# Three-stage decoder layer on eight cores: the first weight transfer moved ahead of 31 semaphore increments, and twelve idle identity products on TensorE

### What does this kernel compute?

```python
q = hidden_states @ Wq
f = hidden_states @ Wf
i = hidden_states @ Wi
q = q * sigmoid(q)
k = 1.0 - sigmoid(f)
g = log_sigmoid(f)
# v = i, 8 heads of 32
o = _gla_scan(q * scale, k, v, g)   # S = exp(g) * S + k v^T ; o = q S
o = o * rsqrt(mean(o * o) + 1e-5) * g_weight
return o @ Wo
...
x = _layernorm(x + linear_attention(x))
x = _layernorm(x + cross_attention(x, ctx_1024))
x = _layernorm(x + experts(x))      # 8 experts, the best 2 for each token
```

### What does the change do?

The transfer of Wf is issued directly after that of x, ahead of the 31 increments; Wq and Wi stay behind them. On TensorE a helper `idle_products` multiplies the identity by itself into bank 2 of the PSUM tile `ps`, a bank that the Wq products later overwrite from the start; eight such products (128 columns each) stand ahead of the first element's transposes and four between the transposes and the Wf products. Nothing that is stored depends on them.

```diff
--- before.py
+++ after.py
@@ -250,14 +250,15 @@
 
         @block.sync
         def _(sp):
+            def load_weights(n, w):
+                sp.dma_start(W[names[n]][:], w.rearrange("(k p) n -> p k n", p=P)).then_inc(loaded_w[n], 16)
+
             sp.dma_start(x_in[:], element(xr, 0)).then_inc(x_loaded, 16)
+            load_weights(0, wf)
             for s in counted:
                 sp.sem_inc(s, 1)
-            def load_weights(n, w):
-                sp.dma_start(W[names[n]][:], w.rearrange("(k p) n -> p k n", p=P)).then_inc(loaded_w[n], 16)
-
-            for n, w in enumerate([wf, wq, wi]):
-                load_weights(n, w)
+            load_weights(1, wq)
+            load_weights(2, wi)
             following.load_first_values(sp, contexts)
             sp.wait_ge(xT_ps, 2)
             sp.dma_start(x_in[:], element(xr, 1)).then_inc(x_loaded, 16)
@@ -377,6 +378,11 @@
                         mm = nc.tensor.transpose(grp[:, i, kt * T + tt * P:kt * T + tt * P + P],
                                                  contexts[:, b, tt, kt * P:kt * P + P], ident[:])
                 mm.then_inc(contexts_ps, 1)
+
+            def idle_products(count):
+
+                for _ in range(count):
+                    nc.tensor.matmul(ps[:, 2, 0:P], ident[:], ident[:], start=True, stop=True, skip_group_check=True)
 
             def unit(i):
                 following.unit_product(i, unit_bank(i), contexts_T).then_inc(units_ps, 1)
@@ -553,7 +559,9 @@
                                       c == 0, c == KT - 1)
                 mm.then_inc(y_ps, 1)
 
+            idle_products(8)
             transposed(0)
+            idle_products(4)
             project(0, 1, "wf", f_ps, a_made)
             project(0, 2, "wq", q_ps, q_made)
             values(0)
```

### What does the profiler show before the change?

The page is one execution under the profiler, slowest core; times in us unless marked ns, Lnnn a source line. Parts: engine busy times, 40 slices in busy tenths (PEclk is TensorE's granted clock), DMA queues, the critical chain, the costliest instruction groups (busy, mean ns, idle before and its releaser), DMA issues.

```text
span 449.8 us, 9562 instructions; the slowest of 8 cores (437.1 to 449.8 us)
## 1 busy us (share of the span) xinstructions
PE 380.8 (85%) x3350; PEld 308.7 (69%) x3350; DVE 297.6 (66%) x794; ACT 208.6 (46%) x587; POOL 161.4 (36%) x271
## 2 busy tenths in 40 slices
PE   5898988998989999999999999778697398999800
PEld 4576766766876788778877878547486397999700
DVE  0999897986577964877968696984774054322254
ACT  3434444454479864766556663740232233444203
POOL 4210202010026423333464146645545436654302
PEclk9989999998999999999999999999989799999965
DMA  6992070613004702030211009595212202521052
GB/s 189 310 270 95 25 259 2 200 61 93 3 1 131 156 14 95 0 95 3 93 50 49 1 3 300 157 242 198 79 38 72 74 16 73 165 71 46 2 187 93
DMA packets 34926, 45.07 MB, mean 100 GB/s; under 512 B 7389, under 2 KB 29152, under 8 KB 33984
## 3 DMA queue, kind: packets, MB, share of 16 engines
q1 hardware_dynamic: 31904, 37.09, 27.6%
q0 software_dynamic: 2976, 7.38, 5.1%
HBM read 30.79 MB, written 14.58 MB: 101 GB/s over the span
## 4 chain that ended last, share of the span: by engine, by line
PE 62%; DVE 18%; ACT 7%; issue 4%; another core or an unknown queue 4%; DMA 2%; POOL 1%; ACTq 0%; DVEq 0%; SPq 0%; POOLq 0%
PE g_ps L68 11%; PE e_yps L68 8%; PE e_hps L68 6%; PE c_score L1356 4%; PE c_ring L61 4%; PE c_ring L1370 4%; PE c_ring L63 4%; PE c_ring L62 4%; PE c_ring L1386 4%; PE g_grp L444 3%; ACT g_diagonal L617 2%; DVE c_top L1593 2%; DVE c_PT L1588 1%; DVE c_stats L1604 1%
## 5 line engine op out<-in xcount | busy, mean ns | idle before, releaser
L1273 POOL TENSOR_SCALAR c_E<-c_E,c_recip 128x256 f32<-128x256 f32 x128 | 60.3, 489 | 78.8 <-DVE c_recip L1599 78.8
L1529 ACT ACTIVATE c_E<-c_score,c_bias 128x256 f32<-128x256 f32 x128 | 58.9, 482 | 2.6 <-DVE c_bias L1595 2.6
L68 PE MATMUL e_yps<-e_w,e_hT 128*128 x184 | 46.8, 401 | 8.1 <-ACT e_hT L2250 8.1
L68 PE MATMUL e_hps<-e_xbT,e_w_of_block 128*128 128x128 f32 x368 | 45.4, 276 | 0.7 <-DVE e_w_of_block L2295 0.4
L2250 ACT ACTIVATE e_hT<-e_hps,e_b_cols 128x128 f32<-128x128 f32 x92 | 26.2, 369 | 42.4 <-PE e_hps L68 24.2
L68 PEld LDWEIGHTS e_hps<-e_xbT,e_w_of_block 128*128 128x128 f32 x368 | 43.1, 192 | 1.6 <-issue 1.5
L68 PEld LDWEIGHTS e_yps<-e_w,e_hT 128*128 128x128 f32 x184 | 35.2, 201 | 13.1 <-issue 8.6
L2306 DVE TENSOR_TENSOR e_y_sb<-e_yps,e_b_rows 128x256 f32<-128x256 f32 x23 | 9.8, 425 | 50.8 <-PE e_yps L68 42.0
L1593 DVE TENSOR_REDUCE c_top<-c_score 128x4 f32<-128x1024 f32 x32 | 39.0, 1218 | 4.0 <-PE c_score L1356 3.9
L1370 PE MATMUL c_ring<-s_ident,c_E 128*128 128x128 f32 x256 | 36.2, 279 | 6.3 <-POOL c_E L1273 3.4
L1370 PEld LDWEIGHTS c_ring<-s_ident,c_E 128*128 128x128 f32 x256 | 27.8, 142 | 15.5 <-issue 8.7
(11 more groups left out here) (264 smaller groups left out, 980.5 us busy)
## 6 DMA issues: line engine op xcount, KB each, us to landing
e_w<-in_L_ffn_w_dram SPq DMA_DIRECT2D x16, 512.0 KB, 11.9
cross_values<-g_staged SPq DMA_DIRECT2D x3, 1024.0 KB, 4.7
dispatched_rows<-s_unfilled SPq DMA_DIRECT2D x1, 3036.0 KB, 20.4
c_V<-cross_values SPq DMA_DIRECT2D x2, 1024.0 KB
e_share<-expert_shares SPq DMA_DIRECT2D x8, 256.0 KB, 4.1
g_x_in<-in_x_dram SPq DMA_DIRECT2D x4, 256.0 KB, 7.3
g_contexts<-in_ctx_dram SPq DMA_DIRECT2D x4, 256.0 KB, 6.6
c_w_values<-in_L_xattn_w_kv_dram SPq DMA_DIRECT2D x2, 512.0 KB, 7.1
```

The costliest lines, as they stand in the source:

```text
L68: return nc.tensor.matmul(out, w, m, start=first, stop=last, skip_group_check=True)
L1273: ins = nc.gpsimd.tensor_scalar(e, e, recip[:, p % 4, j, tt:tt + 1], 1.0, ALU.mult, ALU.mult)
L1529: ins = nc.scalar.activation(E[:, p % 4, j, tt, :], score[:, 2 * (p % 2) + j, tt, :], ACT.Exp, bias=bias[:, p % 4, j, tt:tt + 1], scale=SCALE,
```

### How fast was the old version?

| what | value |
| --- | --- |
| time of 3 runs, median (lowest to highest) | 455.01 us (453.65 to 460.71) |
| profiled execution: its own time | 451.48 us |
| profiled execution: span of the slowest core, core 1 | 449.8 us |
| spans of the eight cores | 437.1 to 449.8 us |
| TensorE (PE) busy over the span | 380.8 us, 85% |
| VectorE (DVE) busy | 297.6 us, 66% |
| ScalarE (ACT) busy | 208.6 us, 46% |
| GpSimd (POOL) busy | 161.4 us, 36% |
| granted TensorE clock, core 1, mean | 0.959 |
| granted TensorE clock, 0 to 20 us / 21.5 to 30 us / 30 to 60 us | 1.00 / 0.80 / 1.00 |
| DMA share (16 engines), 6.4 to 10.1 us / 10.1 to 13.6 us | 0.94 / 1.09 |

### What was predicted before the run?

One starting chain (x, transposes, copy, late Wf, slow-clock Wf products) bounds the kernel; 0.8 plus 0.9 to 1.7 us brings gates 1.7 to 2.5 earlier, about 2 of 455 remain: 452.8 us, range 448.5 to 456.5.

### Did it help?

The kernel now needs 3.3% more time.

| | before | with the change |
| --- | --- | --- |
| median (lowest to highest), 5 runs each | 455.01 us (450.73 to 460.71) | 469.73 us (467.09 to 470.31) |
| ratio | | 1.033, 95% interval 1.029 to 1.037 |
| profiled execution: own time, span | 451.48 us, 449.8 us | 467.09 us, 465.3 us |

The change measured 3.3% slower: about 15 us, where a gain of 2 had been forecast. The ratio is taken over four of the change's five executions, without the one in which the cores of one die took over 1% longer than those of the other. Of the five times of the kernel before, three are those of the page before, and two (450.73 and 456.26 us) came in with the change's. The page of the kernel after, slowest core (core 5): span, busy time, the span in 40 slices.

A forecast was written before the change was run, and what follows sets the result against it.

The forecast's parts named there:

- The strongest way to the other side: Whole kernel: earlier phase makes TensorE's clock fall longer or on more cores, ending at 457 us; over 2% slower: 0.02.
- What an identity product costs: TensorE before the Wf products: a 128-column product takes 0.23 to 0.27 us; transposes lose nothing or a few tenths.
- Wf lands early: Kernel start: Wf, issued 1.9 us earlier, lands near 4.5 to 5 us; its products begin near 5.6, 0.8 us earlier.
- The clock rises earlier: Wf products on TensorE: mostly at 2.4 GHz, taking 1.9 to 2.7 us instead of 3.64, gaining 0.9 to 1.7 us.
- VectorE's chain carries it on, and the loads give some back: After the gates: VectorE carries the 1.7 to 2.5 us onward; full DMA engines return some; about 2 us remain.

### Why was the prediction wrong?

**The main cause of the measured outcome.** The 15 us are a loss of TensorE's clock, not of work. In the profiled execution of the change the granted clock of six cores fell to 0.81 of full speed at 11 to 12 us and stayed there for 160 us. In that stretch core 5 completed 285 matmul instructions in 30 us instead of 353. On one and the same chip such a fall made a core of the unchanged kernel 17.0 to 18.7 us longer, which is the size of what was measured (469.7 against 455.0 us). A pair of cores (0 and 1, 2 and 3, 4 and 5, 6 and 7) is called fallen where both of its cores had a mean granted clock of 0.906 or less. Three of the four pairs had fallen in the profiled execution of the change, and 16 of 20 over its five executions. The kernel before had no 0.81 in its profiled execution and no time above 461 us in its five. Were every microsecond of the stretch TensorE's, 160 us at 0.81 would cost 30 us (an estimate: 160 x 0.19). With Wf's transfer moved and no identity product, a core that fell was 18.8 us behind its neighbour, which did not fall, at the same instruction after the stretch. So somewhat over half of it gets through, and the waits for other engines take up the rest.

**The change is not shown to bring that fall, and on two other chips it did not cost anything.** On a first chip the unchanged kernel itself took 469 to 474 us in six of seven executions. With Wf's transfer moved and no identity product at all, three of six executions were there too, with a 0.81 stretch of the same length in the trace. With the twelve products alone it was all six executions, 470.47 us beside 470.19 for the kernel before. On a second chip the whole change took 452.77 us beside 452.97 for the kernel before, ratio 0.9989 (0.9954 to 1.0025). On a third it took 451.70 beside 453.61, ratio 0.9979 (0.9934 to 1.0025). The fallen pairs of cores:

| | with the eight products ahead | without them |
| --- | --- | --- |
| first chip | 13 of 40 | 15 of 68 (before alone 8 of 28) |
| second chip | 4 of 52 | 5 of 144 |
| third chip | 2 of 96 | 6 of 92 |

The chip changes the share far more than the kernel does. But the second and third chips say little about this fall. A pair that the traces show at 0.81 for 160 us has a mean clock of 0.888 to 0.900. With 0.885 as the lower bound, all 16 fallen pairs of the first comparison and 26 of 28 on the first chip are of this kind, but only 2 of 17 on the other two; the lower clock of the other 15 pairs was 0.80 to 0.88, and none of them was traced. And on the first chip, where the fall is frequent, the whole change was not run, only its parts. There all 10 executions with the eight products ahead were above 465 us, and 11 of 17 without. Were both kinds alike, chance would give a difference like that of the executions in about 1 of 17 cases, and one like that of the pairs in about 1 of 4.

What stays open is why the first comparison had 16 of 20 pairs fallen with the change, while the kernel before had none in its profiled execution and no time above 461 us. The cores' spans hint at an answer: in the profiled execution of before cores 1 and 3 are the slowest (449.8 and 449.5 us) and cores 5 and 7 take 437.1. With the change, cores 0 to 3 took 435 to 440 us where they had not fallen, and cores 6 and 7 up to 449 and 459. Chips of both patterns came up later with the unchanged kernel. So the two profiles very likely come from different chips, and the comparison may in part be one of chips; that is argued, not shown. Against it speak two of the five times of the kernel before, 450.73 and 456.26 us, which came in with the change's; whether on the same chip is not recorded. It is also possible that on some chips TensorE's earlier activity is enough for the fall. It does move its beginning: the clock fell 10.5 to 12.5 us into the span with the eight products ahead, and at 18.5 to 20.5 us with the transfer alone. To decide it, the whole change and the kernel before have to be run side by side on a chip where this fall is frequent; no run here does that.

**Where the forecast went wrong, step by step.**

- *The strongest way to the other side.* This is the step that failed. The forecast named it: the clock falls longer or on more cores, at a price of 457 us with a chance of 0.02 for slower by over 2%. The direction was right and the price was mis-sized: 2 us were put down, and 15 were measured. It was priced from the short stretch of 0.80 mean clock at 21.5 to 30 us, which is something else: there the clock drops to 0.50 for a short while and returns. The fall that came is a level of 0.81 held for about 160 us, and it costs a core 17 to 21 us. No row and no time of before (453.65 to 460.71 us) showed it. The forecast also took the 455 us as the kernel's own, while the same kernel took 470 us on another chip. The chance and the upper bound of the range were too low.
- *What an identity product costs.* The forecast took 0.23 to 0.27 us for one at the low level, counting the eight matmul records of a projection as eight products. They are four products: each f32 product is two instructions. Eight identity products took 3.78 us on most cores, 0.47 each. They held the transposes back from 3.5 to 3.9 us to 4.8 to 5.2 us, and the Wf products began later than before on six of eight cores (7.72 against 6.86 us on core 5) instead of 0.8 us earlier.
- *Wf lands early.* The forecast had it landing at 4.5 to 5 us. It was issued at 1.30 us, and with the transfer alone it needed 2.9 to 4.3 us from there (before 2.7 to 3.6), so it landed at 4.2 to 5.6. Without the identity products the Wf products then began at 5.4 to 5.8 us instead of 5.9 to 6.9, and the copy of the transposes was the last thing that they waited for. Behind the identity products, which end at 6.3 to 7.9 us, the early landing is worth little.
- *The clock rises earlier.* This held: the Wf products took 1.89 to 1.97 us on the eight cores instead of 3.41 to 3.75. It paid for the delay by the identity products and a bit more. The gates were forecast 1.7 to 2.5 us earlier. They came 0.2 to 2.5 us earlier in the first comparison (9.66 against 10.30 us on core 5), and 0.4 to 2.3 us in the traces of the second chip.
- *VectorE's chain carries it on, and the loads give some back.* This held in part. On the second chip, where neither trace had a fall, the first scores began 0.4 to 2.9 us earlier on seven cores and 1.1 us later on one. On the third chip one core's scores stood at 21.57 us because two contexts' transfers landed last, though its gates came at 9.39 us. At the end 0.1 and 0.2% were left (ratios 0.9989 and 0.9979, some 0.5 and 1.0 us), and both intervals hold 1. So the forecast gain of 2 us is not shown. That the times there, 452.77 and 451.70 us, lie near the forecast 452.8 is in part luck, as the kernel before took 452.97 and 453.61 us on those chips and not 455.

The Trainium skill, "TensorE: Matmul & The Clock Gate", section "Seeing it yourself", describes a peak-current limiter that takes a whole die to 13/16 of 2.4 GHz once three of its cores run dense matmuls, and holds while the load lasts. The level agrees: 13/16 is 0.8125, the traces show 0.81. Three points differ, and the measurement decides: here it took pairs, with cores 4 and 5 at 0.81 and cores 6 and 7 of the same die at 1.00; it ended after about 160 us with TensorE still 100% busy; and in the profiled execution of before, where all eight cores ran the same products, none fell to 0.81. The current itself was not measured.

### What carries over to other kernels?

When a change of a few microseconds moves an all-core time by 15, read the granted clock of every core before reading any wait. This kernel had two times 15 to 20 us apart, and five executions all fell on one side; the interval of the ratio says nothing of that. Compare the two kernels on one chip, count the fallen pairs of both, and look whether a fall on another chip is of the same kind before counting it in. Price a filler product by its instructions (an f32 product is two) and place fillers only where they end before the awaited data lands.

### What did the runs show of the hardware?

- The granted clock has a third level, 0.81 of 2.4 GHz, beside the two of 1.2 and 2.4. In the profiled executions it was entered 10.5 to 12.5 us into the span with the eight products ahead, and at 18.5 to 20.5 us with the transfer alone.
- It was held for nearly the same time in all traces that had it, 158.6 to 160.3 us on 16 cores of four executions, and for the same time to within 0.01 us on the two cores of a pair, though TensorE's work went on unchanged at its end.
- In the traces it took pairs of cores, 0 and 1, 2 and 3, or 4 and 5, one to three pairs at a time; by the mean clocks it took 6 and 7 too (0.889 to 0.900 in three executions of the first comparison). Between chips the share of fallen pairs of the same kernel, of whatever kind, went from 29% (8 of 28) to 3% (5 of 144).
- Short drops to 0.50 occur inside and outside of the 0.81 stretch, on every core of every trace, and they are not what separates 452 from 470 us. A few executions took 477 to 493 us, with mean clocks of 0.79 to 0.90 on one or two pairs, and 15 of 17 fallen pairs of the second and third chips had a lower clock of 0.80 to 0.88; none of them was traced, and what happened there is open.
